# Attention stage of an audio tower: argmax sweep and row statistics at other quarters of the group, two mixing products from VectorE to ScalarE

**Trace summary.** How to read it: one execution, slowest core, us unless ns; L and a number is a source line. 1 busy time by engine, 2 the same in 40 slices (tenths; PEclk the granted TensorE clock), 3 DMA queues, 4 the chain that set the end, 5 groups by cost and what they waited for, 6 DMA issues and landing times.

```text
span 582.4 us, 15720 instructions
## 1 busy us (share of the span) xinstructions
PE 491.1 (84%) x4183; PEld 374.8 (64%) x4184; DVE 401.3 (69%) x1397; ACT 345.0 (59%) x773; POOL 359.2 (62%) x606
## 2 busy tenths in 40 slices
PE   2789999968999999899878899986139999999992
PEld 1689999843555545555535555545039999999992
DVE  6778889526777889888878888797724555554550
ACT  1779999967766677676666666653014444444440
POOL 5667888733335677777767777777723454544553
PEclk9999999988999999999999999998559999999997
DMA  9446667300000000000000000001121222222220
GB/s 329 146 133 178 170 178 238 110 1 2 1 2 2 6 16 20 21 20 12 18 13 19 19 14 14 20 16 35 51 66 47 62 67 67 67 62 69 67 58 16
DMA packets 30323, 35.66 MB, mean 61 GB/s; under 512 B 5040, under 2 KB 18994, under 8 KB 30274
## 3 DMA queue, kind: packets, MB, share of 16 engines
q1 hardware_dynamic: 25344, 26.28, 15.8%
q0 software_dynamic: 4256, 8.53, 4.5%
q10 hardware_dynamic: 674, 0.27, 0.2%
HBM read 25.73 MB, written 9.66 MB: 61 GB/s over the span
## 4 chain that ended last, share of the span: by engine, by line
PE 51%; DVE 15%; POOL 12%; issue 11%; ACT 6%; DMA 3%; DVEq 1%; SPq 0%; POOLq 0%; ACTq 0%
PE bank L854 10%; PE bank L861 9%; PE bank L736 5%; PE bank L664 5%; POOL rs L368 4%; POOL rows L388 3%; DVE xs L1030 3%; PE bank L807 3%; PE bank L677 3%; PE bank L794 3%; PE bank L753 2%; PE bank L764 2%; DVE mx L1059 2%; PE bank L808 2%; PE bank L718 2%
## 5 line engine op out<-in xcount | busy, mean ns | idle before, releaser
L483 POOL DMA_INDIRECT out<-eo,er x69 | 68.0, 985 | 79.6 <-DVE eo L1179 76.6
L388 POOL DMA_INDIRECT rows<-row,pos x64 | 67.2, 1051 | 24.1 <-issue 23.2
L1172 DVE TENSOR_SCALAR xs<-w_sb,cols 128x512 f32 x69 | 34.2, 495 | 61.0 <-PE bank L854 59.6
L854 PE MATMUL bank<-ext,xs 128*128 128x128 f32 x552 | 75.7, 281 | 0.0
L861 PE MATMUL bank<-w_sb,xs 128*128 x552 | 73.9, 278 | 0.0
L736 PE MATMUL bank<-xs,qt 128*64 128x512 f32 x256 | 69.9, 624 | 3.7 <-DVE xs L1030 3.3
L1059 DVE TENSOR_REDUCE mx<-bank 128x8 f32<-128x512 f32 x64 | 43.9, 686 | 38.1 <-PE bank L739 35.2
L854 PEld LDWEIGHTS bank<-ext,xs 128*128 128x128 f32 x552 | 68.9, 196 | 1.3 <-issue 1.3
L664 PE MATMUL bank<-w_sc,xt 128*128 128x128 f32 x512 | 69.6, 279 | 0.0
L861 PEld LDWEIGHTS bank<-w_sb,xs 128*128 128x128 f32 x552 | 68.0, 194 | 0.1
L633 ACT ACTIVATE xs<-bank 128x512 f32<-128x512 f32 x69 | 41.2, 597 | 45.2 <-PE bank L854 44.2
(11 more groups left out here) (163 smaller groups left out, 1011.1 us busy)
## 6 DMA issues: line engine op xcount, KB each, us to landing
xs<-in_x SPq DMA_DIRECT2D x64, 256.0 KB, 2.8
er<-rows SPq DMA_DIRECT2D x69, 66.0 KB, 1.8
w_sb<-in_w SPq DMA_DIRECT2D x12, 256.0 KB, 4.9
out<-eo,er POOLq DMA_INDIRECT x69
rows<-row,pos POOLq DMA_INDIRECT x64, 2.4
rows<-pad SPq DMA_DIRECT2D x12, 66.0 KB, 3.1
cst<-in_cf SPq DMA_DIRECT2D x1, 493.0 KB, 4.9
w_att_sb<-in_w_att SPq DMA_DIRECT2D x1, 330.0 KB, 7.2
```

The source lines that it names most:

```text
L388: nc.gpsimd.indirect_dma_start(out=rows[:, :], out_offset=bass.IndirectOffsetOnAxis(ap=pos[:, k, t:t + 1], axis=0), in_=row[:, k, t, 0:ROW ...
L483: nc.gpsimd.indirect_dma_start(out=out, out_offset=bass.IndirectOffsetOnAxis(ap=token, axis=0), in_=eo[:, on.k(0, 4), :], in_offset=None, ...
L854: ins = mm(bank[2 + on.k(2)][:, c * P:(c + 1) * P], w1c[:, on.k(2), c * P:(c + 1) * P], ext[:, on.k(2), :], start=True, stop=True, skip_gr ...
```

**Old kernel.**

| what | before |
|---|---|
| median of 3 runs | 586.14 us (583.46 to 587.6) |
| the profiled execution | 584.49 us, span 582.4 us |
| TensorE products, busy | 491.1 us (84%) |
| VectorE busy | 401.3 us (69%) |
| GpSimd busy | 359.2 us (62%) |
| ScalarE busy | 345.0 us (59%) |
| mixing products on VectorE (L1030), 80 | 44.1 us |
| granted TensorE clock, mean | 0.959 |

**Reference program.**

```python
h = tok(x)                                   # layer norm, einsum 'bsf,fd->bsd', gelu
xn = layernorm(h)
q, k = xn @ Wq.T, xn @ Wk.T
v = (xn @ Wv.T).reshape(b, l, 8, 16).transpose(0, 2, 1, 3)
scores = einsum('bld,hd,bsd->bhls', q, mixing, k)       # keys weighted by mixing, head by head
scores = (scores + einsum('bsd,hd->bhs', xn, Wb)[:, :, None, :]) / 4
h = h + (softmax(scores) @ v) @ Wd.T + bd
xn = layernorm(h)
probs = softmax(xn @ w_gating)
idx1, gate1, gate2 = argmax(probs), max(probs), second(probs)
gate1 = gate1 / (gate1 + gate2 + 1e-9)
h = h + gate1 * expert[idx1](layernorm(xn, gamma))      # w1, gelu, w2
```

**Change tried.** The sweep moves to quarter 0 and the row statistics to quarter 2, between the routing steps. Of the mixing products, VectorE keeps heads 0, 1 and 2 and ScalarE takes 3 to 7, the last of them in quarter 3. The sweep's scratch moves to another bank, and for turns without context work TensorE's count product waits for the whole sweep.

```diff
@@ ScalarE, body2
-                    if t in (1, 2) and runs(S1):
-                        for h in ((5, 6), (7,))[t - 1]:
+                    if t > 0 and runs(S1):
+                        for h in ((3, 4), (5, 6), (7,))[t - 1]:
                             ins = nc.scalar.activation(kmix[:, k1, h, :], kt[:, k1, :], ACT.Copy, scale=mix_sb[:, h:h + 1])
-                        if t == 2:
+                        if t == 3:
                             ins.then_inc(b_kma, 1)
@@ TensorE, body2
                             need(pe, b_cn, T * NG)
+                            need(pe, c_z, ARGMAX * (g5 + 1))
                             need(pe, c_rt, ROUTE * (g5 - 1) + 4)
@@ VectorE: scratch
-            c1 = PV_END + T * (E + 1)
-            zc = bank[1][:, PV_END:c1].rearrange("p (t e) -> p t e", t=T)
-            zm = bank[1][:, c1:c1 + T * E].rearrange("p (t e) -> p t e", t=T)
-            r4 = [bank[1][:, c1 + T * E + i * T:c1 + T * E + (i + 1) * T] for i in range(4)]
+            c1 = c0 + 2 * T * E
+            c2 = c1 + T * (E + 1)
+            zc = bank[0][:, c1:c2].rearrange("p (t e) -> p t e", t=T)
+            zm = bank[0][:, c2:c2 + T * E].rearrange("p (t e) -> p t e", t=T)
+            r4 = [bank[i // 2][:, c2 + T * E + i % 2 * T:c2 + T * E + (i % 2 + 1) * T] for i in range(4)]
@@ VectorE, body2
                         v_.tensor_reduce(mx[:, t % 2, :], sc, X, ALU.max).then_inc(b_mx, 1)
-                        if t == 3 and runs(S1):
-                            mix(4, last=True)
                         dve.wait_ge(b_mx, n + 1)
...
-                    elif t == 3 and runs(S1):
-                        mix(4, last=True)
...
                     if t == 2 and runs(S1):
-                        for h in (1, 2, 3):
-                            mix(h, last=False)
+                        mix(1, last=False)
+                        mix(2, last=True)
...
-                    if t == 1:
-                        chosen(1)
+                    if t == 0:
+                        chosen(1, 2)
                     if t == 2:
                         routed(1)
                     if t == 3:
                         routed(5)
                     if runs(s):
                         v_.reciprocal(rden[:, tt % 2, :, :], cp[:, :, :, DH]).then_inc(b_rd, 1)
-                    if t == 1:
-                        chosen(2)
+                    if t == 0:
+                        chosen(3, 4, 5, 6, 7, 8)
+                    if t == 2:
+                        routed(2, 3)
                         row_stats(0)
-                        chosen(3)
+                        routed(4)
                         row_stats(2)
-                        chosen(4, 5, 6, 7, 8)
-                    if t == 2:
-                        routed(2, 3, 4)
```

**Estimate beforehand.** The edge from a group's mixed keys to the next first score product was taken as the bound, passing from VectorE to ScalarE. Fifteen groups at 0.2 + 0.1 us, about 4 us on 586.1, gave 590 us, range 581 to 597.

**Outcome.** Slower: a run takes 2.0% more time than it did.

| | before | after |
|---|---|---|
| median | 586.02 us (583.46 to 587.6) | 597.36 us (595.74 to 598.49) |
| ratio | | 1.0196, 95% interval 1.0149 to 1.0243 |
| span of the profiled execution | 582.4 us | 596.3 us |
| VectorE busy | 401.3 us | 384.7 us |
| ScalarE busy | 345.0 us | 363.1 us |

The account below looks back on a forecast made before the run.

Parts of the forecast that it names:

- What bounds the turn: First score product of each attention group: waits on VectorE's late head 4 mixing product, worth at most 0.52 us a group.
- ScalarE's chain: Value copies to ScalarE's last product: 6.62 us work, 1.33 for two products, about 0.55 exponential, 8.50 us, no VectorE waits.
- The sum of the edge: Fifteen coupled groups at 0.2 us for the later score product plus 0.1 us for the sweep, about 4 us.
- The sweep: First quarter: the moved sweep goes into an idle gap of 1.72 us and probably overflows by 0.1 to 0.3 us.
- The way to the other side: At the score product: if ScalarE's work packs tighter, 0.52 us comes back in up to twelve groups, ending near 580 us.

**Why the prediction missed.**

The prediction was 590 us, 581 to 597, most likely within 1%. It came out at 597.36 us, 2% slower, just past the end of that range.

**What bounds the turn: right for the kernel after, read from one turn for the kernel before.** It said that the first score product, which waits for all mixed keys of the group before, ties the turns together, and that this edge would pass from VectorE to ScalarE. It did: in the eight full turns of the attention stage (those in which every step has work) TensorE now waits there 0.52 to 0.65 us for ScalarE's last mixing product. Before, only four of these eight turns had the wait of 0.52 us on VectorE, and the three for which the profile lists none were just 0.1 to 0.2 us shorter (17.26 to 17.34 us against 17.45 or 17.46).

**ScalarE's chain: right.** It was counted at 8.50 us from the value copies to the end of the last product. The kernel after has 8.28 us, with no wait left in it.

**The sum of the edge: right in total by luck, wrong in its parts.** It was 0.2 us in fifteen turns plus 0.1 us for the sweep, 4.5 us, put at about 4. The whole change with the clock held up, by eight useless transposes per turn in TensorE's waits, took 588.42 us against 583.49, 4.9 us more, and fourteen turns of its attention stage took 244.3 us against 239.8, 4.5 us more. But the full turns pay only 0.05 to 0.25 us each. The first three turns pay about 1.06 us each (17.40 against 16.33 us) and the next three 0.59 to 0.78 us: TensorE had no wait at the score product there, so ScalarE's two products come through for the larger part. All these add up to 6.2 us. One turn of 19.4 us before, with a stall of 1.9 us, became 17.7 us and gave 1.7 us back, which was not counted on. One full turn was taken as the measure for all.

**The step that failed: the clock was left out.** The prediction priced TensorE's longer waits at their own length and put nothing for TensorE's clock, without a reason. But every full turn now has two waits close together, 0.92 us for the norm and 0.52 to 0.65 us for the last product, with 0.66 us of transposes between. Before, the norm's was 0.30 us, and the other 0.52 us in half of the turns. In six of the fourteen turns the granted clock falls from 1.00 (2.4 GHz) to 0.50 (1.2 GHz) for a while: in five of them at the end of the second of two such waits (0.92 to 1.48 us and 0.46 to 0.61 us), in one behind the first alone (0.89 us). The four score products then take 1.92 to 1.98 us, not 1.08, and the turn's mean clock is 0.90 or 0.91. Against the same turns with the waits filled by useless transposes, these six are 1.11 to 1.76 us longer, 9.1 us together. Filling the waits brought the ratio from 1.0196 to 1.0085, 6.5 us of 586. The Trainium skill, "TensorE: Matmul & The Clock Gate", section "A second HAM failure mode: psum-queue depth-cycling", states that short idle times between groups of products can make the clock swing between its two levels. The trace agrees, with waits of 0.46 to 1.48 us.

**The sweep: right that it costs little.** It was said to overflow its gap by 0.1 to 0.3 us. With the sweep and the statistics moved alone the kernel was 0.4% slower (585.10 against 583.49 us). Beside the moved products it even wins time: these alone took a ratio of 1.0422, the whole change 1.0196.

**The way to the other side: not taken.** It said that 0.52 us would come back in up to twelve groups if ScalarE packed tighter. Only four turns had that wait, and it was not VectorE's to give up: the score product waits for a mask product of GpSimd too, and VectorE's last product was held until about 0.30 us behind that mask. With the sweep moved alone it started earlier and only took longer, 2.41 us where the median is 0.476 us.

**Main cause.** The two mixing products that went to ScalarE. Moved alone they took the kernel to 607.01 us against 583.49 (ratio 1.0422). In the whole change the larger part of the loss, about 6.5 us, is TensorE's clock, which falls behind the waits that ScalarE now causes: with the waits filled it stays at full and that part is gone. The smaller part, 4.9 us, is what is left then: the longer turns, above all the early ones. With one of the two products back on VectorE seven of the eight full turns were shorter than before the change (for two of them 17.09 and 17.27 us against 17.34 and 17.45), so the moved sweep is not what lengthens them.

**What to carry to other kernels.**

When work goes to an engine that releases TensorE once per turn, add up that engine's chain to the release in the early and the full turns alike, and then see what TensorE's idle times become. Short waits can cost more through the clock than by their length: here waits of 0.46 to 1.48 us cost a further 1.1 to 1.8 us in each turn in which the clock fell. The granted clock turn by turn shows which turns lost time in this way, and a few useless transposes in the waits test it. A wait for a short product is also worth reading twice: if the product's longest instance is several times its median, it was itself held up. And one turn is not a measure for all: count in how many turns the wait is there.

**What was not expected of the hardware.**

- The clock fell behind pairs of short waits such as 0.92 and 0.61 us, but not in each turn that had them: in six of fourteen turns of the whole change, and in two of fourteen of the profiled execution with the products alone moved, where a third wait came on top. With the sweep moved alone the two waits were 0.31 and 0.89 to 1.11 us in the eight full turns, 1.2 to 1.4 us together against 1.4 to 1.6 us, and the clock stayed at 1.00 in all. A single wait of 1.88 us in the kernel before left it at 1.00 as well. Which turn is hit is not settled by these runs.
- Executions of one program (the products alone moved) lay 8 us apart, 603.38 and 611.33 us, with a mean clock of 0.943 and 0.929.
- A VectorE product of 128x512, 0.476 us by its median, took up to 2.42 us beside a GpSimd product of 1.90 us, and ended 0.27 to 0.30 us behind it in 28 turns of two kernels, in eight of them although it was recorded as starting first.
